# Mixture-of-experts attention in one kernel of four layers: pairs of heads in TensorE tiles

**Profile.** One profiled execution on the slowest core, in us unless ns is written; L12 is line 12 of the kernel. 1 busy time (PEld: TensorE's weight loads), 2 busy tenths in 40 slices (PEclk: granted clock), 3 DMA queues, 4 the chain that ended last, 5 costly groups with the idle time before them and its releaser, 6 DMA issues. The chain is left out here.

```text
span 1025.2 us, 9999 instructions; the slowest of 8 cores (1016.6 to 1025.2 us)
## 1 busy us (share of the span) xinstructions
PE 603.6 (59%) x2634; PEld 335.1 (33%) x2644; DVE 689.8 (67%) x1963; ACT 423.0 (41%) x1052; POOL 301.6 (29%) x280
## 2 busy tenths in 40 slices
PE   4599578638354769898979676689962000000165
PEld 2367432227323223232323234356661000000054
DVE  4711454260375999999988935855565999999642
ACT  3243146414224325454555422444412666666012
POOL 0000000021002989897967701600002422210100
PEclk9799859959765889999999986777765555555555
DMA  8500410000005966786755400000000000000100
GB/s 248 141 1 1 134 31 1 1 0 2 1 21 118 258 178 197 161 209 160 192 152 146 93 0 0 1 1 1 1 0 2 1 1 1 0 1 0 42 0 11
DMA packets 27217, 64.20 MB, mean 63 GB/s; under 512 B 3724, under 2 KB 6680, under 8 KB 27032
## 3 DMA queue, kind: packets, MB, share of 16 engines
q1 hardware_dynamic: 27160, 63.56, 23.9%
HBM read 62.37 MB, written 0.79 MB: 62 GB/s over the span
## 5 line engine op out<-in xcount | busy, mean ns | idle before, releaser
L1423 POOL TENSOR_TENSOR L_W<-l2a_in_row,l2a_uT 128x512 f32<-128x512 f32 x128 | 160.2, 1281 | 54.2 <-DMA l2a_in_row<-l2a_row_store 54.2
L1649 DVE TENSOR_TENSOR_SCAN L_W<-psum,L_W 128x1024 f32<-128x1024 f32 (+1 forms) x84 | 147.2, 1773 | 15.1 <-ACT psum L1379 13.7
L1285 PE MATMUL psum<-l2a_products,ident 128*128 128x512 f32 x256 | 129.3, 630 | 0.3
L2012 ACT ACTIVATE l3a_ring<-l3a_pre 128x32 f32<-128x32 f32 x512 | 106.1, 232 | 49.5 <-DVE l3a_pre L2061 49.1
L2061 DVE TENSOR_TENSOR_SCAN l3a_pre<-psum,l3a_ring 128x64 f32<-128x64 f32 x512 | 121.2, 278 | 5.1 <-POOL l3a_ring L2022 0.8
L1379 ACT ACTIVATE psum<-l2a_deltaT,side_by_side 128x511 f32<-128x511 f32 x128 | 83.9, 683 | 96.7 <-DVE L_W L1649 96.7
L1998 PE MATMUL psum<-turned,l3a_xr 128*128 128x128 f32 x8 | 2.1, 441 | 157.8 <-DVE l3a_xr L2073 157.8
L1435 POOL TENSOR_TENSOR l2a_products<-L_W,l2a_out_row 128x512 f32<-128x512 f32 x52 | 66.1, 1272 | 43.5 <-DVE L_W L1649 42.7
L1285 PEld LDWEIGHTS psum<-l2a_products,ident 128*128 128x128 f32 x256 | 50.3, 202 | 47.5 <-issue 42.5
L2022 POOL TENSOR_TENSOR l3a_ring<-l3a_x_in,side_by_side 128x256 f32<-128x256 f32 x64 | 39.3, 626 | 89.6 <-DVE l3a_pre L2061 78.7
L980 POOL CAST l1b_ones<-ones 128x128 bf16<-128x128 f32 x1 | 0.3, 291 | 201.7 <-SPq L890 201.7
(11 more groups left out here) (539 smaller groups left out, 1241.3 us busy)
## 6 DMA issues: line engine op xcount, KB each, us to landing
l2a_in_row<-l2a_row_store SPq DMA_DIRECT2D x64, 512.0 KB, 4.3
l2a_out_row<-l2a_row_store SPq DMA_DIRECT2D x52, 256.0 KB, 4.4
side_by_side<-in_side_by_side_dram SPq DMA_DIRECT2D x1, 2321.0 KB
L_W<-in_L_ffn_W_dram SPq DMA_DIRECT2D x1, 2048.0 KB
L_W<-in_L_ffn_wi_dram SPq DMA_DIRECT2D x1, 2048.0 KB, 11.2
l0a_wmod<-in_L_wmod_dram SPq DMA_DIRECT2D x4, 384.0 KB, 9.2
l3b_mask<-_ffn_attention_mask_dram SPq DMA_DIRECT2D x1, 1024.0 KB, 5.9
turned<-in_turned_dram SPq DMA_DIRECT2D x1, 512.0 KB, 7.5
```

Source lines behind the costliest of these rows:

```text
L1285: ins = nc.tensor.matmul(total[:, :], m.ident[:, :], products[:, p % SUMMED, i, :], start=(p == 0 and i == 0), stop=(p == PAIRS - 1 and i ...
L1423: nc.gpsimd.tensor_tensor(inputs[:, n % INPUTS, :], in_row[:, p % LOADS_IN, n % 2, :], uT[:, :], ALU.mult)\
L1649: nc.vector.tensor_tensor_scan(state[p % STATES][:, rows, :].rearrange(both), decay[:, rows, :].rearrange(both), inputs[:, at + rows.start ...
L2012: nc.scalar.activation(ring[:, (t + 1) % RING, own, 0], pre[:, own, 1], ACT.Tanh).then_inc(step_done[c], 1)
```

**Old kernel.**

- median of 3 runs (lowest to highest): 1036.97 us (1024.76 to 1063.95)
- the profiled execution: 1027.01 us, span 1025.2 us on its slowest core
- PE, DVE, ACT, POOL busy over the span: 59%, 67%, 41%, 29%
- this half: first instruction after the half before: 620.9 us from the span's start
- first matmul of it that needs the normalized input, turned (L1750): 629.3 us
- first scores (L1768): 645.3 us
- last scores start: 742.9 us
- last sum of eight heads ends (L1928): 771.5 us
- first instruction of the next half: 778.2 us
- granted TensorE clock, 680 to 700 us: 0.81
- the same, 745 to 762 us: 0.66
- the same, 762 to 775 us: 0.50

**Task.**

```python
def _L2_ffn_ref(x, Wq, Wk, Ws, Wd, Wv, Wo):
    B, T, D = (4, 256, 128)
    H, DH, E, SEL = (8, 64, 5, 2)
    def _topk_mask(logits, k):
        _, idx = jax.lax.top_k(logits, k)
        return jnp.sum(jax.nn.one_hot(idx, logits.shape[-1], dtype=logits.dtype), axis=-2)
    ...
    scale = dh ** (-0.5)
    q = (x @ Wq).reshape(b, t, h, dh).transpose(0, 2, 1, 3)
    k = (x @ Wk).reshape(b, t, h, dh).transpose(0, 2, 1, 3)
    gl_v = (x @ Ws).reshape(b, t, h, e)
    wv = _topk_mask(gl_v, SEL) * jax.nn.sigmoid(gl_v)
    xv = jnp.einsum('btd,edk->btek', x, Wv)
    v = jnp.einsum('bthe,btek->bhtk', wv, xv)
    scores = jnp.einsum('bhid,bhjd->bhij', q * scale, k)
    probs = jax.nn.softmax(scores, axis=-1)
    attn = jnp.einsum('bhij,bhjd->bihd', probs, v)
    gl_o = (x @ Wd).reshape(b, t, h, e)
    mask_o = _topk_mask(gl_o, SEL)
    out = jnp.einsum('bthe,bthk,ekd->btd', mask_o, attn, Wo)
    return out
```

**Change tried.** Heads go in pairs. The two heads' scores are two matmuls with 64 rows each, in row tiles (0, 0) and (64, 0) of the array, and the keys are no longer padded. In the product with the values, the values are stationary (64 columns per head, in column tiles (0, 0) and (0, 64)) and the turned exponentials move, so that the result comes out turned; it is copied and transposed back. ScalarE scales the queries by the negative scale as it copies them, so that VectorE takes a minimum and needs no multiplication after it. The best two of five are counted by ten comparisons of pairs, without a tie table, on the gates of the values first and on those of the outputs later. Sums over experts and over heads become trees of additions. The first product of values with gates moves to VectorE, the last gating and the addition to X move to GpSimd, and six of the eight projections move in between the first steps. The product with the values starts four steps (of two heads) after the first scores. The core of the diff, added lines only:

```diff
+    STEPS = TILES // 2
+    HALF = PAIRS // 2
+    EXPS, TURNED_EXPS = 4, 12
+    def pv_step(p):
+        return max(p + 2, 4 + p // 2)
+    def back_step(p):
+        return pv_step(p) + 1
+    def mix_step(j):
+        return back_step(PAIRS * j + PAIRS - 1) + 2
+    def out_step(j):
+        return mix_step(j) + 1
+    LAST = out_step(NT - 1) + 1
...
+        def score_bank(t):
+            return bank[2 * (t // 2 % 2) + t % 2]
+        def exps(t):
+            return wi[:, t % EXPS, :]
+        def expsT(t):
+            i = t % TURNED_EXPS
+            return wo[:, i, :] if i < 8 else wi[:, EXPS + i - 8, :]
...
+                def attend(p):
+                    pe.wait_ge(turn_read, use['tile', 2 * p + 1] + 1)
+                    if p == 0:
+                        pe.wait_ge(values_ready, NT)
+                    else:
+                        pe.wait_ge(attT_ready, p)
+                    j, pair = divmod(p, PAIRS)
+                    for c in range(NT):
+                        for i in range(2):
+                            h = 2 * pair + i
+                            ins = nc.tensor.matmul(pv_bank[DH * i:DH * (i + 1), 0:P], values[:, c, h * DH:(h + 1) * DH],
+                                                   expsT(2 * p + i)[:, c * P:(c + 1) * P], start=(c == 0), stop=(c == NT - 1),
+                                                   tile_position=(0, DH * i))
+                    ins.then_inc(pv_made, 1)
+                for s in range(LAST):
+                    if s < STEPS:
+                        if s == 0:
+                            pe.wait_ge(logits_copied, 1)
+                        if s == 1:
+                            pe.wait_ge(xv_ready, NT)
+                        if s < PAIRS:
+                            pe.wait_ge(qk_ready, 2 * s + 2)
+                        if s >= 2:
+                            pe.wait_ge(exps_ready, 2 * s - 2)
+                        j, pair = divmod(s, PAIRS)
+                        for i in range(2):
+                            rows = slice(DH * i, DH * (i + 1))
+                            nc.tensor.matmul(score_bank(2 * s + i)[:, :], qT[rows, pair, j * P:(j + 1) * P], kT[rows, pair, :],
+                                             start=True, stop=True, tile_position=(DH * i, 0)).then_inc(scores_made, 1)
+                    if s < PAIRS - 1:
+                        project(2 * s + 2)
+                        project(2 * s + 3)
+                    for p in range(STEPS):
+                        if back_step(p) == s:
+                            pe.wait_ge(attT_ready, p + 1)
+                            if p >= HALF:
+                                pe.wait_ge(back_read, p // HALF)
+                            at = p % PAIRS * P
+                            nc.tensor.transpose(back_bank[:, at:at + P], attT[:, p % 2, :], m.ident[:, :]).then_inc(back_made, 1)
+                    for j in range(NT):
+                        if mix_step(j) == s:
...
+                        attend(now[0])
+                    for t in (2 * s - 2, 2 * s - 1):
+                        if 0 <= t < TILES:
+                            k = use['tile', t]
+                            pe.wait_ge(exps_ready, t + 1)
+                            if k >= 2:
+                                pe.wait_ge(turn_read, k - 1)
+                            for c in range(NT):
+                                ins = nc.tensor.transpose(turn_bank[k % 2][:, c * P:(c + 1) * P], exps(t)[:, c * P:(c + 1) * P],
+                                                          m.ident[:, :])
+                            ins.then_inc(exps_turned, 1)
+                    if len(now) > 1:
+                        attend(now[1])
...
+                def copy_attended(p):
+                    act.wait_ge(pv_made, p + 1)
+                    if p >= 2:
+                        act.wait_ge(back_made, p - 1)
+                    nc.scalar.activation(attT[:, p % 2, :], pv_bank[:, 0:P], ACT.Copy).then_inc(attT_ready, 1)
...
+                for s in range(LAST):
+                    if s < PAIRS - 1:
+                        copy_projection(2 * s + 2)
+                        copy_projection(2 * s + 3)
+                    if s < STEPS:
+                        for t in (2 * s, 2 * s + 1):
+                            j, h = divmod(t, H)
+                            act.wait_ge(lowest_ready, t + 1)
+                            if t >= EXPS:
+                                act.wait_ge(exps_turned, t - EXPS + 1)
+                            nc.scalar.activation(exps(t), score_bank(t)[:, :], ACT.Exp, bias=lowest[:, j, h:h + 1], scale=-1.0,
+                                                 accum_out=total[:, j, h:h + 1]).then_inc(exps_ready, 1)
+                    for j in range(NT):
+                        if mix_step(j) == s:
...
+                    now = [p for p in range(STEPS) if pv_step(p) == s]
+                    if now:
+                        copy_attended(now[0])
+                    for t in (2 * s - 2, 2 * s - 1):
+                        if 0 <= t < TILES:
+                            act.wait_ge(exps_turned, t + 1)
+                            if t >= TURNED_EXPS:
+                                act.wait_ge(pv_made, (t - TURNED_EXPS) // 2 + 1)
+                            nc.scalar.activation(expsT(t), turn_bank[use['tile', t] % 2][:, :], ACT.Copy).then_inc(turn_read, 1)
+                    if len(now) > 1:
+                        copy_attended(now[1])

...
+                def best_two(part):
+                    of, count = logits[:, :, part, :], mask[:, :, part, :]
+                    for d in range(1, E):
+                        nc.vector.tensor_tensor(higher[:, d - 1, :, :, 0:E - d], of[:, :, :, d:E], of[:, :, :, 0:E - d], ALU.is_gt)
+                    for d in range(E - 1, 0, -1):
+                        dve.drain()
+                        nc.vector.tensor_tensor(count[:, :, :, 0:E - d], count[:, :, :, 0:E - d], higher[:, d - 1, :, :, 0:E - d], ALU.add)
+                        if d in (1, 2):
+                            dve.drain()
+                        nc.vector.tensor_tensor(count[:, :, :, d:E], count[:, :, :, d:E], higher[:, d - 1, :, :, 0:E - d],
+                                                ALU.subtract)
                     dve.drain()
...
+                def sum_values(j):
+                    if j:
+                        dve.wait_ge(gated_ready, j)
+                        dve.drain()
+                    four = prod[:, j % 2, 0:4, :]
+                    nc.vector.tensor_tensor(pair_sum[:, :, :], four[:, 0:2, :], four[:, 2:4, :], ALU.add)
+                    dve.drain()
+                    nc.vector.tensor_tensor(pair_sum[:, 0, :], pair_sum[:, 0, :], pair_sum[:, 1, :], ALU.add)
+                    dve.drain()
+                    nc.vector.tensor_tensor(values[:, j, :], pair_sum[:, 0, :], prod[:, j % 2, 4, :], ALU.add).then_inc(values_ready, 1)
...
+                def mix_product(j, half):
+                    heads = slice(half * H // 2, (half + 1) * H // 2)
+                    nc.vector.reciprocal(inverse[:, heads], total[:, j, heads])
+                    dve.drain()
+                    of_mask = mask[:, j, H + half * H // 2:H + (half + 1) * H // 2, :].rearrange("p h e -> p e h")
+                    nc.vector.tensor_tensor(weight[:, :, heads], of_mask, bc(inverse[:, heads].unsqueeze(1), [P, E, H // 2]), ALU.mult)
+                    dve.drain()
+                    dve.wait_ge(back_made, PAIRS * j + HALF * (half + 1))
+                    at = half * HALF * P
+                    nc.vector.tensor_tensor(mix_prod[:, :, :, :],
+                                            bc(back_bank[:, at:at + HALF * P].rearrange("p (h k) -> p h k", h=H // 2).unsqueeze(1),
+                                               [P, E, H // 2, DH]),
+                                            bc(weight[:, :, heads].unsqueeze(3), [P, E, H // 2, DH]), ALU.mult).then_inc(back_read, 1)
...
+                def mix_sum(j, half):
+                    dve.drain()
+                    nc.vector.tensor_tensor(mix_two[:, :, :, :], mix_prod[:, :, 0:2, :], mix_prod[:, :, 2:4, :], ALU.add)
+                    dve.drain()
+                    nc.vector.tensor_tensor(mix_half[:, half, :, :], mix_two[:, :, 0, :], mix_two[:, :, 1, :], ALU.add)
+                    if half:
                         dve.drain()
...
+                for s in range(LAST):
+                    if s < STEPS:
+                        for t in (2 * s, 2 * s + 1):
+                            j, h = divmod(t, H)
+                            dve.wait_ge(scores_made, t + 1)
+                            nc.vector.tensor_reduce(lowest[:, j, h:h + 1], score_bank(t)[:, :], AX.X, ALU.min).then_inc(lowest_ready, 1)
+                    if s < NT - 1:
+                        sum_values(s + 1)
+                    for q in range(2 * NT):
+                        if back_step(HALF * q + HALF - 1) == s - 1:
```

(147 more changed lines are left out.)

91 lines of the change are left out of this document (33 added, 58 removed).

**Effect.** Faster: a run takes 3.6% less time than it did.

The kernel took 996.76 us in the median (996.57 to 997.6, five runs) against 1036.97 us before (1024.76 to 1063.95, five runs): a ratio of 0.9636, with a 95% interval of 0.9577 to 0.9694. The prediction was 997 us. The point was met, but by luck: the half gained 8 to 11.5 us more than forecast, and 14 us were lost in code that the change does not touch.

What follows compares the result with a forecast made beforehand. The prediction took TensorE to bound the half's middle and VectorE both ends. Savings of 8 us (pace), 12 us (start) and 12 us (tail) made about 32 us; from 1027 us it predicted 997 us, range 982 to 1017.

Steps and rivals of the forecast that it cites:

- the sums' gain: Both ends of the half: trees of about 2.7 us replace early 4.57 us reductions; the tail's last sum takes 2 us.
- The total of the half: Whole changed half, ending at 775.7 us before: should end about 32 us earlier.
- The pace: Middle of the half, at TensorE's pace: a pair takes about 4.6 us in place of 5.30, saving 8 us over twelve pairs.
- the tiles overlap: Pairs' matmuls: side by side, scores take 1.29 us in place of 2.58, values some 1.4 us in place of 2.36.
- The start: First heads of the half: early reductions become trees of about 2.7 us, TensorE's backlog starts earlier, worth 12 us.
- The tail: From the last scores to the half's end: some 12 us shorter, with a 2 us last sum over half the heads.
- the gain reaches the end: After the half: nothing that follows changes, so the gain of about 32 us reaches the kernel's end.
- The way to a slower kernel: Pairs: tiles run serially, clock stays 0.50, a pair takes some 9 us, kernel 1047 us; slower by over 2%: chance 0.05.

**Why the point was met although two of its terms were not.**

The main cause of the shorter time is that the changed half takes 40 us less (153.7 us on the four cores of before whose granted clock reached 1.00, 113.6 us after), and the largest part that was measured by itself is VectorE's narrower sums in smaller pieces. With the wide reductions alone put back the half took 134.3 us, 20.7 us more; with the tiles alone undone 124.4 us, 10.8 us more; with both undone 138.5 to 141.8 us on cores at a granted clock of 0.97 to 1.00. So 25 to 28 us of the 40 hang on these two. The prediction saw both parts, but it put the sums' gain at the two ends of the half alone; 8.7 us of the 20.7 lie in the pace of the pairs between them.

1. **The total of the half was under-counted: forecast 32 us, measured 40 us, and 43.5 us between the two profiled cores.** The terms do not give the point either: 1027 - 32 is 995 us and not 997. What made it come out was a loss that the prediction did not have: in the run after the slowest core lost 13.9 us in two untouched halves at a lower granted clock (0.79 and 0.66 in place of 0.89 and 0.77). The half's 43.5 us less, 14.5 us lost ahead of it and 1.2 us less behind it leave 30.2 us between the profiled executions, and 30 us was forecast. The two errors cancelled, and that is luck; on the cores without that loss the kernel ended at 979 to 981 us.
2. **The pace was mis-sized: 8 us forecast, 20.7 us measured.** The prediction set 5.30 us for a pair before against 4.6 us after. The first is a distance from start to start, the second a sum of durations, and durations overlap: a head's three rows add up to 1.29 + 0.70 + 1.18 = 3.17 us and yet follow at 2.65 us. Counted alike, the prediction's own terms save 1.75 us a pair, 21 us over twelve pairs. That this is the measured sum is luck again, as the measured one is made up otherwise. The 5.30 us came from a stretch at a granted clock of 0.81 in which VectorE had nothing but the maxima to do. On cores whose clock reached 1.00 a pair took 4.38 us where nothing held it up, but 5.78 us on average, since VectorE's product and reduction for each eight heads, 2.82 + 4.52 us, held the maxima and the granted clock fell to 0.50 behind TensorE's standstills. After, a pair took 3.98 us on average and not 4.6: at a clock of 1.00 throughout, the scores of a pair cost 1.13 us and the values 1.09 us, where 1.29 us had been read at 0.81 and 1.4 us estimated.
3. **That the tiles overlap was right.** With the scores' row tiles alone undone a pair's scores took 1.88 us in place of 1.13, a factor of 1.66. The Trainium skill, page "TensorEngine Tiling (Array Packing)", section "Overview", gives up to 2 times for a contraction of at most 64; the trace stays below that. In the half it was worth 3.8 us only; the other 7.0 us of the tiles are left to the values in column tiles.
4. **The start was over-counted, and went the other way at first: 12 us forecast, 5.0 us measured at the ninth exponential.** An earlier start of TensorE's work was to bring the 12 us. The first scores did come 11 us earlier, but the first exponential, which waits for VectorE's minimum, came 4.8 us later. The sums themselves had the forecast length, 2.6 us in place of 2.7. But VectorE's product took 7.22 us, the second comparisons 5.08 us and one sum 4.49 us, because each waited for a product that GpSimd ran at the time; the prediction had no term for that. With all products on VectorE the product took 2.83 us and the comparisons 0.73 us, the first exponential came 8.7 us earlier and the half took 110.5 us.
5. **The tail was nearly right: 12 us forecast, 14.5 us measured.** With the wide sums put back the time behind the last exponential grew by 8.3 us, with the tiles undone by 1.8 us.
6. **That the gain reaches the end was right.** The halves follow one another; from the next half's first instruction to the end the slowest core took 246.9 us before and 245.7 us after.

The way to a slower kernel that the prediction named, tiles one after another at a clock of 0.50, did not occur: the tiles overlapped, and the granted clock from the 9th to the last exponential was 1.00. Its mean there had been 0.89 before on the cores whose clock reached 1.00 at all.

What stays open is how the last 12 to 15 us divide over the steps by pairs, the minimum without a multiplication behind it, the comparisons by pairs, the projections between the first steps, and the higher granted clock; no run separates them. Nor is it shown how much of a wide sum's 20.7 us is the wait itself and how much the lower clock behind it.

**What to carry to other kernels.**

Read a stage's pace over the whole stretch, with the periodic work of the other engines in it, and not from its best moments: the blocks that seem to stand beside the path are in the pace. An in-order engine that must answer quickly (here VectorE's maximum for each head) should get its long work in short pieces: with a sum of 4.5 us put back TensorE stood still for 2.06 us at a time, with sums of 0.5 to 0.8 us for 1.4 us at most. Look at the clock behind a standstill too: behind the two shown here it was 0.50 for 3.4 and 6.8 us. And before a GpSimd operation is set beside VectorE's, look whether VectorE's operations there have two operands in SBUF: three products of 4.6 us on GpSimd held VectorE up for 12 us in all, more than the 8.5 us that it took to make the three itself.

**What the runs showed of the hardware.**

VectorE's operations with two SBUF operands that began during a GpSimd product ended only behind it: 7.22 us in place of 2.83 (with the product beginning 0.01 us ahead), 5.08 in place of 0.73 for four comparisons, 4.49 in place of 1.23. The Trainium skill, page "SBUF — State Buffer", section "SBUF: two separate sides", says that GpSimd and a VectorE operation with two inputs in SBUF, where GpSimd's operation reads SBUF too, use one pair of ports, which whoever starts first holds for its whole instruction; the trace agrees. Reductions with one operand in PSUM took their usual 0.64 us beside a product. But one operand alone is no safeguard: before, in the first microseconds of the half, two tiny operations with one SBUF operand ended together with a fill by GpSimd, and took 2.10 and 2.03 us where they take 0.17 and 0.16 us after:

```profile
620.89 3.51 POOL L1856 MEMSET l2b_kT<- 128x4096 f32 x1 [28.39 <-SPq L1740]
...
622.33 2.10 DVE L207 COPY mean<-l2b_moments 128x4 f32<-128x4 f32 x1
622.40 2.03 DVE L208 TENSOR_SCALAR rstd<-l2b_moments 128x4 f32<-128x4 f32 x1
```

A standstill of TensorE was followed by the lower clock level, 1.2 GHz, in two cases shown above: 3.26 us without work before, then 0.50 for 6.8 us; 2.06 us with the wide sums put back, then 0.50 for 3.4 us. Transposes took 1.95 us there in place of 1.10.

The granted clock also differs between cores in one execution and one stretch. With both parts undone, cores 0 and 2 show this from 676 to 732 us:

```profile
676.00:732.00 56.00, 53.41 (x350) 41.49 (x348) 32.60 (x33) 29.86 (x74) 1.82 (x4) 1.00 0.00 1
```

```profile
676.00:732.00 56.00, 55.54 (x309) 43.24 (x308) 27.55 (x26) 25.70 (x64) 1.82 (x4) 0.81 0.01 1
```

Core 0 is at the upper of the two levels, 2.4 GHz, throughout; core 2 stands at 0.81, between them, and does 41 matmul instructions less in the same time. From the 9th to the last exponential core 0 took 56.4 us and core 2 65.3 us: 8.9 us at the same program, about as much as the tiles were worth in that stretch.
